# A mixture-of-experts tile whose rows, tag and weights come in one transfer

**Trace summary.** One profiled execution on the slowest core, in us unless ns is written; L12 is line 12 of the kernel. 1 busy time (PEld: TensorE's weight loads), 2 busy tenths in 40 slices (PEclk: granted clock), 3 DMA queues, 4 the chain that ended last, 5 costly groups with the idle time before them and its releaser, 6 DMA issues. The chain is left out here.

```text
span 1423.7 us, 26014 instructions
## 1 busy us (share of the span) xinstructions
PE 1272.0 (89%) x8278; PEld 974.3 (68%) x8278; DVE 1163.8 (82%) x1866; ACT 924.6 (65%) x1549; POOL 997.0 (70%) x890
## 2 busy tenths in 40 slices
PE   4588679667999999999999999999989979999996
PEld 2345345436778777867786778778767768878874
DVE  2998998899999999999999999999998635455450
ACT  4778678755896789578957895778554423333332
POOL 5998979877997899799969996999681511111111
PEclk9899899878999999999999999999999989999998
DMA  3111131236687888888878887878886999999995
GB/s 97 63 37 55 58 113 32 83 107 207 224 280 251 284 275 286 250 277 283 282 251 281 274 283 258 277 243 290 284 279 202 330 348 348 351 345 356 342 342 130
DMA packets 153480, 333.06 MB, mean 234 GB/s; under 512 B 32448, under 2 KB 32960, under 8 KB 153344
## 3 DMA queue, kind: packets, MB, share of 16 engines
q1 hardware_dynamic: 137280, 293.31, 59.3%
q0 software_dynamic: 16064, 38.09, 11.7%
HBM read 284.36 MB, written 47.00 MB: 233 GB/s over the span
## 5 line engine op out<-in xcount | busy, mean ns | idle before, releaser
L633 POOL TENSOR_TENSOR dbu<-du,brep 128x512 f32<-128x512 f32 x512 | 673.8, 1478 | 70.5 <-DVE h L1008 54.8
L1008 DVE TENSOR_TENSOR_SCAN h<-bank,state,dbu 128x512 f32<-128x512 f32 x512 | 647.4, 1274 | 41.9 <-ACT bank L846 40.0
L1348 PEld LDWEIGHTS bank<-xT,w_gu 128*128 128x128 f32 x4544 | 535.6, 193 | 46.5 <-issue 46.5
L1348 PE MATMUL bank<-xT,w_gu 128*128 128x128 f32 x4544 | 553.4, 276 | 7.6 <-issue 7.6
L846 ACT ACTIVATE bank<-delta,a_neg 128x512 f32<-128x512 f32 x512 | 350.8, 687 | 240.7 <-DVE h L1008 238.5
L1282 PEld LDWEIGHTS bank<-ident,h 128*128 128x128 f32 x2048 | 244.0, 146 | 238.0 <-DVE x L1024 96.7
L1282 PE MATMUL bank<-ident,h 128*128 128x128 f32 x2048 | 325.6, 285 | 89.6 <-DVE x L1024 66.0
L1024 DVE SCALAR_TENSOR_TENSOR x<-bank,ct,x 128x512 f32<-128x512 f32 x440 | 320.2, 728 | 11.4 <-PE bank L1282 10.7
L662 POOL DMA_INDIRECT out<-ysb,aux x71 | 112.4, 1583 | 249.5 <-ACT ysb L907 206.2
L1361 PE MATMUL bank<-w_down,act 128*128 128x512 f32 x432 | 208.1, 594 | 1.5 <-issue 0.8
L1130 DVE TENSOR_TENSOR act<-act,bank 128x512 f32<-128x512 f32 x71 | 48.4, 681 | 143.3 <-PE bank L1348 143.3
(11 more groups left out here) (156 smaller groups left out, 967.2 us busy)
## 6 DMA issues: line engine op xcount, KB each, us to landing
w_gu<-expert_weights SPq DMA_DIRECT2D x71, 2048.0 KB, 9.6
w_down<-expert_weights SPq DMA_DIRECT2D x108, 512.0 KB, 8.5
brep<-b_rows SPq DMA_DIRECT2D x127, 256.0 KB, 6.3
xt<-sorted_rows SPq DMA_DIRECT2D x71, 256.0 KB, 7.2
delta<-expert_weights SPq DMA_DIRECT2D x34, 512.0 KB, 10.9
x_in<-x SPq DMA_DIRECT2D x8, 1024.0 KB, 5.8
out<-x SPq DMA_DIRECT2D x8, 1024.0 KB, 12.8
aux<-sorted_rows SPq DMA_DIRECT2D x142, 0.5 KB, 6.1
```

The source lines that it names most:

```text
L633: gp.tensor_tensor(dbu[:, st % BR], du[:, c % 2, k], brep[:, m % BRR], ALU.mult).then_inc(S["dbu_ready"], 1)
L1008: V.tensor_tensor_scan(h[:, m % HG, k], da[st % DAR][:], dbu[:, st % BR], state[:, n, k:k + 1], ALU.mult, ALU.add).then_inc(S["scan_done"], 1)
L1348: last = nc.tensor.matmul(ring_bank(what, g)[:, j * P:(j + 1) * P], w_gu[:, g % 2, k, half * H + j * P:half * H + (j + 1) * P], xT[:, g % ...
```

**Starting point.**

| what | value |
|---|---|
| median of three runs | 1423.49 us |
| the profiled execution: time, span | 1425.42 us, 1423.7 us |
| busy share of the span | TensorE 89%, VectorE 82%, GpSimd 70%, ScalarE 65% |
| 330 to 1010 us (scan and tiles): TensorE, VectorE, ScalarE busy | 654.13, 645.08, 526.36 us |
| 1010 to 1420 us: TensorE, VectorE, ScalarE busy | 382.68, 234.61, 160.84 us |
| DMA share in those two | 0.80 and 0.84 (to 700, to 1010 us); 0.93 |
| DMA packets, those under 512 B | 153480, 32448 |

**Task.**

```python
x = x + selective_scan(layernorm(x))      # h = exp(delta*A)*h + (delta*u)*B;  y = sum_n h*C + u*D
z = layernorm(x)
logits = (z * rsqrt(mean(z*z) + 1e-6) * F**-0.5 * router_scale) @ router_logits
probs = softmax(logits); choices = top2(logits)
weights = probs / sum(probs of the two)
for every (token, expert) pair, sorted by expert:
    g, u = z @ w_gate[expert], z @ w_up[expert]
    o = (gelu(g) * u) @ linear[expert] * per_expert_scale[expert]
    x[token] += weights[token, expert] * o
```

**Patch.** The rows of a tile are loaded whole, 521 numbers each, into a wider `xt`. ScalarE (first 45 tiles) or VectorE (the other 26) copies the last nine numbers into `aux`, which is nine numbers wide. The two small transfers go. SyncE's load waits for ScalarE's copy of the transposed rows where it waited for TensorE's transposes, and no longer for the older additions. `weigh` loads the tile's expert into a register of ScalarE and reads the scale at that column.

```diff
-        xt = sb("xt", [P, XTR, DM])
-        aux = sb("aux", [P, AUXR, 2])
+        xt = sb("xt", [P, XTR, ROW])
+        aux = sb("aux", [P, AUXR, ROW - TAG])
...
                 elif g >= XTR:
-                    full(sp, "xT", g - XTR)
+                    taken_away(sp, "xT", g - XTR)
                 else:
                     full(sp, "y", EARLY, g)
-                wait(sp, "added", (g - AUXR + 1) * 16)
                 row = sp.value_load(t_row[0:1, g:g + 1], min_val=0, max_val=E * REGION)
-                e = sp.value_load(t_exp[0:1, g:g + 1], min_val=0, max_val=E - 1)
-                sp.dma_start(xt[:, g % XTR], sorted_rows[bass.ds(row, P), 0:DM]).then_inc(xt_in[g % XTR], 16)
-                sp.dma_start(aux[:, g % AUXR, 0:1], sorted_rows[bass.ds(row, P), TAG:TAG + 1],
-                             allow_slow_non_contiguous=True).then_inc(aux_in[g % AUXR], 16)
-                sp.dma_start(aux[:, g % AUXR, 1:2], sorted_rows[bass.ds(row, P), bass.ds(e + WCOL, 1)],
-                             allow_slow_non_contiguous=True).then_inc(aux_in[g % AUXR], 16)
+                sp.dma_start(xt[:, g % XTR], sorted_rows[bass.ds(row, P), :]).then_inc(xt_in[g % XTR], 16)
...
             def copy_xT(g):
                 full(ac, "xT", g)
+                wait(ac, "added", (g - AUXR + 1) * 16)
+                nc.scalar.copy(aux[:, g % AUXR], xt[:, g % XTR, TAG:]).then_inc(S["aux_ready"], 1)
...
             def weigh(g):
                 full(ac, "o", g)
-                ac.wait_ge(aux_in[g % AUXR], (g // AUXR + 1) * 32)
+                ac.wait_ge(S["aux_ready"], g + 1)
                 wait(ac, "added", (g - 1) * 16)
-                nc.scalar.activation(ysb[:, g % 2], ring_bank("o", g)[:], ACT.Copy, scale=aux[:, g % AUXR, 1:2])\
+                ac.wait_ge(S["tables"], batch_of(g))
+                e = ac.value_load(t_exp[0:1, g:g + 1], min_val=0, max_val=E - 1)
+                nc.scalar.activation(ysb[:, g % 2], ring_bank("o", g)[:], ACT.Copy, scale=aux[:, g % AUXR, bass.ds(e + 1, 1)])\
                   .then_inc(free("o", g), 1)
...
                 dv.wait_ge(xt_in[g % XTR], (g // XTR + 1) * 16)
                 full(dv, "up", g - 2)
-                by_square = xt[:, g % XTR].rearrange("p (k j b) -> p j k b", k=KB, j=TB)
+                wait(dv, "added", (g - AUXR + 1) * 16)
+                V.tensor_copy(aux[:, g % AUXR], xt[:, g % XTR, TAG:]).then_inc(S["aux_ready"], 1)
+                by_square = xt[:, g % XTR, 0:DM].rearrange("p (k j b) -> p j k b", k=KB, j=TB)
```

More of the change, by code:

```diff
@@ L180, in selective_scan_moe_kernel @@
             "ex_in ex_ready rows_ready slots_ready rows_out chosen_ready vec_own tables pad_ready "
-            "pads_placed added tag_ready mean_ready mean2_ready down_half filled adder_ready pad_again rows_turned").split()}
+            "pads_placed added tag_ready mean_ready mean2_ready down_half aux_ready filled adder_ready pad_again rows_turned").split()}
         ring_free = [sem(f"ring_free{i}") for i in range(len(ring))]
@@ L187, in selective_scan_moe_kernel @@
         xt_in = [sem(f"xt_in{i}") for i in range(XTR)]
-        aux_in = [sem(f"aux_in{i}") for i in range(AUXR)]
         block = ctx.enter_context(nc.Block())
@@ L859, in scale @@
                     ac.wait_ge(S["sums_done"], sums(c, n - 1, t))
-                nc.scalar.activation(xt[:, t], hT[q % HTR][:], ACT.Copy, scale=ct[:, c % 2, t, n:n + 1]).then_inc(S["scaled"], 1)
+                nc.scalar.activation(xt[:, t, 0:DM], hT[q % HTR][:], ACT.Copy, scale=ct[:, c % 2, t, n:n + 1]).then_inc(S["scaled"], 1)
             def save_states(m):
@@ L1291, in add_up @@
                 pe.wait_ge(S["scaled"], scales(q + 1))
-                last = nc.tensor.matmul(ring_bank("y", c, t)[:], ident[:], xt[:, t], start=n == 0, stop=n == states(c) - 1)
+                last = nc.tensor.matmul(ring_bank("y", c, t)[:], ident[:], xt[:, t, 0:DM], start=n == 0, stop=n == states(c) - 1)
                 if n == states(c) - 1:
```

**Outcome.** New time over old: 1.0031, so close to no change.

The changed kernel takes 1428.33 us (median of 8 runs, 1426.59 to 1430.31) against 1424.36 us (8 runs, 1423.46 to 1424.87) of the kernel before on the same chip: a ratio of 1.0031, 95% interval 1.0022 to 1.0040. It is slower by 0.31%, by this ratio about 4.4 us (the two medians are 4.0 us apart). The profiled execution took 1427.73 us, with a span of 1426.0 us. Their traces show where steps fall behind, and not the whole of the 4.4 us.

What follows compares the result with a forecast made beforehand. The prediction took VectorE to set the pace during the scan and TensorE's matmuls behind it. From 1423.5 us, +6 (late decays), +0.7 (last weighing) and -1 (thinner queue) gave about 1429, lowered to 1427.5 us, range 1420 to 1436.

Steps and rivals of the forecast that it cites:

- Slower, about 1427.5 us: Whole kernel: 1427.5 us predicted, range 1420 to 1436; slower by over 0.2% given a chance of 0.48.
- The sum: Whole kernel: 1423.5 + 6 + 0.7 - 1, about 1429 us; 1427.5 was said since ScalarE's waits may take more.
- The register load, priced at 0.7 us from SyncE's queue: ScalarE, just before each weighing: a load estimated at 0.7 us from SyncE's weight transfer; +0.7 us at the last weighing.
- A third of the tiles at 0.4 us, +6 us on VectorE's path: Scan, ScalarE's 45 tiles: 0.9 us added work each, mostly hidden in waits; late decays in a third cost VectorE 6 us.
- Neither engine that sets the pace waits for those: SyncE's queue: VectorE and TensorE don't wait for the two small transfers and register load removed, so little gain, perhaps 1 us.
- Perhaps 1 us where the last chunk's tiles begin: Start of the last chunk's tiles: removing the small transfers and SyncE's register load gains perhaps 1 us.

**Why the prediction was right, and which of its terms were not.**

**The main cause of the measured +0.31%** is two waits that the change put in: the register load on ScalarE ahead of every weighing, and SyncE's load of the rows, which waits for ScalarE's copy of the transposed rows where it waited for TensorE's transposes. With the load taken out of the changed kernel it took 1423.76 us, 1.0002 of the kernel before; with SyncE's wait put back to its old place, 1424.84 us, 1.0011; with both, 1422.38 us, 0.9990. Put into the kernel that has neither, the load costs about 3.0 us, the wait about 1.7 us, and both together 5.8 us, from which the rest of the change gives back 1.4 us. Taken out of the changed kernel one at a time, the load gives back 4.1 us and the wait 2.8 us; the intervals are too wide to tell the two ways of counting apart.

- **"Slower, about 1427.5 us".** Right: 1428.33 us, inside the range of 1420 to 1436. The sum came to 1429 us, and 1.5 us were taken off by judgement.
- **The register load, priced at 0.7 us from SyncE's queue.** Right. At the end, where nothing hides it, the last weighing began 0.65 us behind TensorE where it had been 0.02 us. The load itself is a row of 0.27 us, and register arithmetic at its own line one of 0.15 us; the kernel before with the load alone, which uses no index, has both rows, and its last weighing began 0.57 us behind TensorE. The Trainium skill, "DMA: Bandwidth & Descriptors", section "Latency and other measured facts", gives a floor of about 600 ns for a tensor_load, the name under which the trace lists this load. Here the load's own row is at 0.27 us below that, and the measured row decides; the whole delay with its arithmetic is near it.
- **"A third of the tiles at 0.4 us, +6 us on VectorE's path"**: in 15 of the first 45 tiles the load and the new copy were to make a scan's decay (ScalarE's input to VectorE's scan) late. The mechanism was right and the size was not. The scan steps behind a weighing lost 2.4 us in the profile and those beside the copy of nine numbers 0.5 us, 2.9 us together. Ten scan steps lost time to the load, where 15 were counted on, and by 0.24 us on average; elsewhere the load was done while earlier work still ran: at 817 us the weighing followed its decay without a gap, as before.
- **"Neither engine that sets the pace waits for those" (the two small transfers).** That held: without them the kernel before took 1423.49 us, 0.9997 of it. The step that failed is that the prediction looked only at what the change takes from SyncE's queue and put the wait that it moves there at nothing, without a reason. The row load stands ahead of the gate, up and down weights in SyncE's queue. With that one wait moved in the kernel before, nothing else, TensorE stood 14.2 us for down weights between 330 and 1010 us and the kernel took 1428.12 us, 1.0038 of the kernel before. In the changed kernel the same wait of TensorE is 5.4 us; there SyncE needs 2.5 us from the rows to the down weights and not 4.0, for the two small transfers no longer stand between them. In the profile it cost VectorE 2.3 us, which nearly fills the gap between the 6 us forecast for the scan and the 2.9 us found. That the total came out so near is luck: one term was about twice too large and another was missing.
- **"Perhaps 1 us where the last chunk's tiles begin".** Not shown. Between the end of the scan and the gelu of tile 52 the changed kernel's profile won 1.3 us on that of the kernel before; but the kernel before with the register load alone, which keeps the small transfers, won 1.1 us there too. Without the small transfers the kernel before took 0.9997 of its time, with an interval from 0.9988 to 1.0006: a gain that this measurement can't tell from none. The DMA packets under 512 B fell from 32448 to 12000 with the change, and behind the scan that relief bought nothing: the gelus of tiles 51 to 53 are 10.58 us apart in both profiles, and from 1190 to 1400 us neither has a wait of TensorE.
- **The spread** of the changed kernel (3.7 us over 8 runs) is wider than that of the one before (1.4 us). A wait of 2.1 us for weights at the same place was followed by a lower clock in one profile and not in another, and cost 2.3 us and 0.6 us. That this is what spreads the times is not shown, and one run speaks against it: with SyncE's wait put back alone the times spread over 4.9 us (11 runs), and its trace has no such wait.

**What to carry to other kernels.**

When a buffer gets a second reader, look at who frees it and what stands behind that wait. Here, at 690 and at 970 us, the load of the rows went out 4 to 5 us later, the down weights behind it in SyncE's queue 2 to 3 us later, and the loss showed at another engine and another tensor. Before small transfers are merged, find an engine that waits for them; here none did, and what replaced them, a register load on a busy engine, cost more than they had. That load cost its full 0.65 us at the end, where ScalarE had run out of work, 0.5 us at 466 us, and nothing at 817 us, where ScalarE still had work to do: so measure the price at a place where nothing hides it, and then count how many such places there are. And when two profiles differ at some place, look for the same difference in the profile of a kernel that lacks the suspected cause, as with the 1.3 us behind the scan.

**What the runs showed of the hardware that was not expected.**

TensorE's granted clock fell behind a short stand (a stretch in which the engine stood waiting) in a stage that had been at the full clock: in the changed kernel, after 2.08 us of waiting for weights, the stretch from 983 to 987 us had 0.58 of full speed, a mix of the 1.2 and the 2.4 GHz level, and a down matmul took up to 1057 ns where the median is 592. In the kernel before with SyncE's moved wait alone, the longest of its six stands for weights (3.43 us) was followed by 0.73 over the next 6.3 us:

```profile
702.70:709.00 6.30, 6.23 (x24) 4.06 (x25) 4.59 (x6) 5.19 (x10) 5.61 (x5) 0.73 1.05 345
```

A stand of 2.1 us in the changed kernel without the register load, and four of 2.3 to 2.7 us in the kernel with the moved wait, were not followed by a lower clock. A stand of only 1.56 us, ahead of the transposes of `rows` (from 1107 us in the kernel with the moved wait), was followed by 1.2 GHz from 1109.95 to 1113.36 us there, and the same stand in the kernel before, also 1.56 us, was not. So the length of the stand alone does not decide it in these traces; what does was not tried.

The load of one number into a register of ScalarE is not one instruction: the changed kernel's trace shows a load of 0.28 us (median of 71, 0.84 at most), register arithmetic of 0.15 us, a bounds check of 0.02 us and, for the address that the weighing uses, 0.05 us more, none of which the profile's page counts as busy time. ScalarE's busy time, with the new copy in it, rose only from 924.6 to 929.5 us, and the cost of the load shows as "issue" ahead of the weighing.
